# A mixer stage in which the next group's tiles are turned in pairs instead of one by one

**Profiler page.** The page is one execution under the profiler, slowest core; times in us unless marked ns, Lnnn a source line. Parts: engine busy times, 40 slices in busy tenths (PEclk is TensorE's granted clock), DMA queues, the critical chain, the costliest instruction groups (busy, mean ns, idle before and its releaser), DMA issues.

```text
span 2309.6 us, 33288 instructions
## 1 busy us (share of the span) xinstructions
PE 2148.6 (93%) x10719; PEld 1736.6 (75%) x10719; DVE 1635.2 (71%) x3057; ACT 979.6 (42%) x1607; POOL 1099.2 (48%) x1336
## 2 busy tenths in 40 slices
PE   8989999999999018999999999999999999999996
PEld 5667777777787006888888888888888888888885
DVE  6745555454555786777787787878878778777775
ACT  5643333323231103454544544544545544545442
POOL 5645756566665504154363363353463453453423
PEclk9989999999999558999999999999999999999998
DMA  9652525353432706688697796786787877877870
GB/s 296 188 161 94 187 98 183 110 171 122 159 112 92 139 8 136 116 177 165 135 184 158 136 188 153 137 187 153 147 176 160 152 161 159 158 162 152 165 148 37
DMA packets 372457, 341.78 MB, mean 148 GB/s; under 512 B 33824, under 2 KB 298032, under 8 KB 371280
## 3 DMA queue, kind: packets, MB, share of 16 engines
q1 hardware_dynamic: 342352, 254.62, 50.7%
q0 software_dynamic: 27136, 84.41, 12.1%
q10 hardware_dynamic: 2816, 0.80, 0.2%
HBM read 237.92 MB, written 101.83 MB: 147 GB/s over the span
## 4 chain that ended last, share of the span: by engine, by line
PE 61%; DVE 1%; issue 0%; DMA 0%; POOL 0%; ACT 0%; POOLq 0%; DVEq 0%
PE bank L1388 60%; PE bank L1416 1%; PE bank L1381 0%; DMA e_xe<-xn,e_idx 0%; POOL out_dram L1756 0%; DVE e_both L1592 0%; DVE e_six L1618 0%; DVE e_hot_hi L1537 0%; DVE e_done L1627 0%; POOL e_xe L1783 0%; DVE e_done L1624 0%; DVE e_hot_tok L1544 0%; DVE e_hot_lo L1540 0%; DVE e_xet L1643 0%; DVE e_blocks_out L1553 0%
## 5 line engine op out<-in xcount | busy, mean ns | idle before, releaser
L1388 PE MATMUL bank<-e_w,e_hr 128*128 128x512 f32 x3072 | 739.0, 390 | 0.0
L1388 PE MATMUL bank<-e_xet,e_w 128*128 128x512 f32 x3072 | 735.4, 389 | 1.7 <-DVE e_xet L1643 1.7
L1388 PEld LDWEIGHTS bank<-e_xet,e_w 128*128 128x128 f32 x3072 | 576.6, 188 | 121.6 <-issue 1.9
L1388 PEld LDWEIGHTS bank<-e_w,e_hr 128*128 128x128 f32 x3072 | 574.6, 188 | 118.5
L1458 ACT ACTIVATE e_h<-bank,b 128x512 f32<-128x512 f32 x256 | 176.5, 689 | 707.2 <-issue 493.1
L1520 DVE TENSOR_TENSOR e_hr<-e_h,e_hr 128x512 fp32r<-128x512 f32 x256 | 176.6, 690 | 301.7 <-ACT e_hr L1460 301.5
L830 PE MATMUL bank<-m_xt,w_in 128*128 128x512 f32 x1536 | 366.3, 394 | 1.4 <-DVE m_xt L1018 1.4
L1708 POOL DMA_INDIRECT e_xe<-xn,e_idx_part x240 | 276.1, 1151 | 139.7 <-issue 80.4
L830 PEld LDWEIGHTS bank<-m_xt,w_in 128*128 128x128 f32 x1536 | 286.6, 189 | 60.3 <-DVE m_xt L1018 1.8
L1727 POOL DMA_INDIRECT rows<-e_both,e_idx_acc x60 | 61.2, 1020 | 348.2 <-DVE e_both L1592 339.0
L830 PE MATMUL bank<-w_out,m_yr 128*128 128x512 f32 x768 | 187.4, 396 | 0.0
(11 more groups left out here) (276 smaller groups left out, 2307.6 us busy)
## 6 DMA issues: line engine op xcount, KB each, us to landing
w1n<-in_L_ffn_fc_weight_dram SPq DMA_DIRECT2D x256, 256.0 KB, 7.0
w2n<-in_L_ffn_fc_weight_dram SPq DMA_DIRECT2D x256, 256.0 KB, 7.9
xg<-in_L_attn_x_dram SPq DMA_DIRECT2D x32, 1024.0 KB, 8.8
rows<-m_zero SPq DMA_DIRECT2D x16, 1056.0 KB, 8.5
out_dram<-m_v SPq DMA_DIRECT2D x16, 1024.0 KB, 4.3
rows<-m_v SPq DMA_DIRECT2D x16, 1024.0 KB, 6.5
xn<-m_xn SPq DMA_DIRECT2D x16, 1024.0 KB, 5.3
toep<-decay SPq DMA_DIRECT2D x32, 276.0 KB, 7.1
```

The lines of the kernel that those rows point to most:

```text
L1388: ins = pe.matmul(bank, w, m, start=first_mm and n == 0, stop=last_mm and n == len(ops) - 1)
```

**Starting point.**

| what | value |
|---|---|
| time, median of 3 runs | 2310.21 us (2309.15 to 2310.89) |
| profiled execution, its own time | 2311.42 us |
| its span | 2309.6 us |
| TensorE matmuls busy | 2148.6 us, 93% |
| VectorE busy | 1635.2 us, 71% |
| ScalarE busy | 979.6 us, 42% |
| GpSimd busy | 1099.2 us, 48% |
| gated product, VectorE, line 1068, mean of one | 750 ns |
| head of y, ScalarE, line 929 | 621 ns |
| head of a turned tile, ScalarE, line 911 | 581 ns |
| rest of a turned tile, VectorE, line 1018 | 680 ns |

**Reference program.**

```python
xn = layernorm(layernorm(x))                  # per token, over 512 channels
x_proj, z = split(xn @ W_in.T + b_in)         # 512 -> 2 x 512
x_mean = causal_convolution(x_proj @ W_B.T)   # 16 channels; done ahead of the mixer stage
y = (x_mean @ W_C.T + D_skip * x_proj) * silu(z)
x = x + layernorm(y @ W_out.T + b_out + residual)
# then: route x to 16 experts, each takes 512 tokens, gelu MLP, weighted sum, layernorm, residual
```

**Modification.** Behind the first and the third row of the skip stage TensorE turns nothing; behind the second it turns tiles 0 and 1 of the next group, behind the fourth tiles 2 and 3. The order of ScalarE's and VectorE's work is as before.

```diff
                 for i in range(DT):
                     skip_and_conv(group, i)
-                    if group < GROUPS - 1:
-                        turn_x(group + 1, (i,))
+                    if group < GROUPS - 1 and i % 2:
+                        turn_x(group + 1, (i - 1, i))
```

**After the run.** The kernel needs nearly the same time, 0.31% more.

The kernel with the pairs takes 2316.94 us in the median of 7 runs (2314.05 to 2318.93), against 2310.08 us before in as many (2307.93 to 2310.89): 6.9 us more. The ratio is 1.0031, 95% interval 1.0020 to 1.0042, so slower by more than 0.2% by the median, with the lower end of the interval just there.

A forecast was written before the change was run, and what follows sets the result against it. VectorE's chain behind the skip stage binds TensorE at the logits' turn: 1.2 us later less 0.32 slack gives 0.9, taken as 0.7 to 0.8 in 15 groups, 11 us with saved changes. Forecast 2321 us, range 2310 to 2330.

The forecast's parts named there:

- The side and the place: Slower by over 0.2% at chance 0.75, through VectorE's chain behind the skip stage, waited for at the logits' turn.
- The gated product: VectorE's fourth, behind skip row 4: turn (0.6), head (0.58) and rest (0.68) go ahead, starting it 1.2 us later.
- The slack of 0.32 us: Spare time of VectorE's output sum behind the fourth gated product before the change, taken off the 1.2 us delay.
- The size: Net loss over the whole kernel: 0.7 to 0.8 us for each of 15 groups, 11 us, saved changes counted in.
- VectorE's cast of the convolution's output: In VectorE's chain, 0.91 us before; might run shorter or longer at its new place, since GpSimd's work stands still.
- The loss: At the turn of the logits, 0.7 to 0.8 us in each of 15 groups.
- The way to 2308 us: VectorE's moved subtraction and the slack use up the delay, only saved changes remain; within 0.2% had chance 0.20.
- the subtraction behind the fourth row: VectorE's, 1.50 us before; might run shorter or longer, and 0.69 us as in other rows on the strongest other side.
- The saved changes between matmuls and transposes: On TensorE, two fewer in each of 15 groups at 0.1 us at most each, saving 2 to 3 us.
- the 0.09 of the prediction: Pitch in us of TensorE's short transposes; four explain 0.35 of the about 0.45 us of a turned tile.

**Why the kernel became slower, and where the prediction was right and where it missed.**

The main cause is the order of VectorE's work behind the fourth row of the skip stage. A turned tile is split in two: ScalarE copies it out as the head, and VectorE subtracts the head to get the rest. VectorE's next task there, by a fixed order, is the rest of tile 2 of the next group, which with the pairs is turned only behind that row. So VectorE waits for the turn and for ScalarE's copy, and the fourth gated product, whose matmuls are done, starts 1.16 us later in the group (25.46 us after its first matmul instead of 24.30). The first output sum (the first projected tile plus its bias) and the biased logits behind it come 0.5 us later, and TensorE waits 0.99 us instead of 0.53 at the turn of the logits in 14 groups: 14.1 us instead of 7.7 over all 15. The step from one group to the next is 0.50 us longer in these 14, 7.0 us in all. With only tiles 0 and 1 paired the kernel took 2308.99 us against 2311.07; with only tiles 2 and 3 paired, 2318.15. With both pairs, but with ScalarE's heads and VectorE's rests taken in pairs too, behind their work for the current group's second and fourth row, it took 2308.83 us against 2310.18, and the wait was back at 0.5 us.

Point by point:

- The side and the place were right. The forecast was 2321 us (2310 to 2330), slower by a wait at the turn of the logits that VectorE's chain sets; 2316.94 us was measured, with 6.4 of the 6.9 us in that wait.
- The gated product was forecast 1.2 us later by the turn, the head and the rest ahead of it. It was 1.16 us.
- The slack of 0.32 us that the output sum had before was counted rightly, and it was used up. With pairs, and the split of the convolution's output moved out of VectorE's way, the sum had 0.62 us of slack and the kernel took 2309.79 us; the same move in the kernel before left it at 2310.95 against 2311.07.
- The size was off, 11 us forecast against 6.9. The mis-sized term is VectorE's cast of the convolution's output, of which the prediction said only that it might run shorter or longer, and for which it took nothing off. It took 0.91 us before and 0.41 after in each of the 14 groups that lost time, 0.50 us less. With it the sum is 1.16 of delay, less 0.32 of slack, less 0.50 of the cast, plus 0.16 of the subtraction (1.66 instead of 1.50): 0.50 us, against 0.51 measured at the output sum.
- The loss was counted in 15 groups. It fell in 14: in the first group the output sum had 1.44 us of slack before, and the wait at the turn stayed at 0.27 us.
- The way to 2308 us was that the subtraction behind the fourth row, moved, would take 0.69 us and use up the delay. It took 1.66 us instead of 1.50, for it still stood beside GpSimd's additions. Only in the first group did it take 0.69, as it had before, and that group's wait did not grow.
- The saved changes between matmuls and transposes were taken at 2 to 3 us, by 0.1 us at most for each. They gave 0.07 us per group, 1 us in 14. Eight transposes in a row take 1.03 us and one takes 0.27, so they step by 0.11 us and not by the 0.09 of the prediction, and the change itself is the smaller for it. Of the 1 us nothing reached the end: TensorE's next part waited up to 0.3 us for the late subtraction (3.8 us in 14 groups, in its weight loads), so that it came to the turn of the logits no earlier, and there it waited for VectorE anyway. With heads and rests in pairs too, the step from one group to the next was 37.80 us, against 37.84 to 37.89 before.

Why the cast became shorter is read from the timelines of one group before and after. GpSimd's four additions of the output bias, before:

```profile
698.34 5.79 POOL L1000 TENSOR_TENSOR m_xb<-m_xb,m_b_row 128x512 f32<-128x512 f32 x4
```

after:

```profile
704.98 5.49 POOL L1000 TENSOR_TENSOR m_xb<-m_xb,m_b_row 128x512 f32<-128x512 f32 x4
```

Before, they end at 704.13, and the cast that began at 703.51 ends at 704.42, 0.29 us behind them. After, they end at 710.47 and the cast begins at 711.54, in the clear. With only tiles 0 and 1 paired, the cast still began 0.63 us ahead of the end of the additions and took 0.91 us; in the four other rearrangements it began at their end or behind it and took 0.41 or 0.42. The Trainium skill, in "SBUF — State Buffer", section "Who interferes with whom", states that a VectorE cast in a mode that uses both port pairs and a GpSimd instruction exclude each other for a whole instruction, and that the second to start is blocked until the first has finished. The trace agrees in the order: the slow cast ends just after GpSimd's last addition. It does not agree to the last tenth, since a cast blocked for those 0.62 us and then taking 0.41 would need 1.03 us, and 0.91 was measured. That the cause is this lock was not tried by itself; the two durations are measured.

**What to carry to other kernels.**

When a producer's steps are grouped, group the consumers' fixed order with them, or move other work out of the way behind it; both brought the time back here. A consumer that asks for the first of a pair at its old place waits for the pair, and holds up ready work behind it. Look for the wait in the queue of an engine with much idle time (VectorE is 71% busy in the kernel before), and judge the shift at the next point where the bottleneck waits for that engine, with the slack there taken off. Price instructions at their new places: one that ran beside GpSimd's work may become shorter when it moves off it.

**What the runs showed of the hardware.**

- A change of TensorE between fp32r matmuls and a block of transposes costs little: two fewer of them in a group gave 0.07 us, 0.03 to 0.04 us each.
- VectorE's cast of 128x512 fp32 values took 0.41 us clear of GpSimd's additions of the output bias and 0.91 us when it started 0.62 us ahead of the end of the last of them.
- VectorE's subtraction of the same size with two operands in SBUF took 1.0 to 1.8 us when it ran wholly or mostly beside these additions. In most other rows it took 0.69 us, also beside GpSimd's scaling of the normalized tiles (line 988).
